# A two-layer image network on one core: early loads and narrower waits at the stage boundaries, edges-only clears, and GpSimd sums over the channel halves in the local attention

## The diff under test

The window part's constants and its first two input chunks are loaded by the non-local part's queue, before the second image's results. The non-local part's TensorE waits for its first weights alone, and for the other weights and the bfloat16 identity only where it uses them. The window part's mean and variance are each taken from one sum of the two channel halves, made by GpSimd, with one matmul call in place of two. The window part no longer waits for its output stores at its end; VectorE does, in the convolution, behind its first copies. The convolution clears the edges of its padded tile, columns 0 to 3 and 67 to 71 of 72, in place of all of it. The flip matrix is loaded at the convolution's start. In the MLP one semaphore counts from 1 instead of 0, with its waits raised by 1. The clear of `band` (L750) stays GpSimd's first work in the window part.

```diff
@@ non-local part: sync
+                else:
+                    for dst, src in constants:
+                        sp.dma_start(dst, src).then_inc(constants_landed, 16)
+                    sp.wait_ge(y_stored, 16 * (GROUPS + 1))
+                    for k in range(2):
+                        sp.dma_start(inputs[:, k], x1[0].rearrange("(k p) n -> p k n", p=P)[
+                            :, :, bass.ts(k, CHUNK)]).then_inc(inputs_landed[k], 16)
@@ non-local part: tensor
-            pe.wait_ge(weights_landed, 16 * LOADS)
-            pe.wait_ge(ident_ready, 1)
+            pe.wait_ge(wqk_landed, 16)
...
                 def project_values(c):
+                    if c == 0:
+                        pe.wait_ge(weights_landed, 16 * LOADS)
...
+                pe.wait_ge(ident_ready, 1)
                 shift_rows(b, 0)
@@ window part: sync
-            for dst, src in ((vec_sb[:], vec), (qkvw_sb[:], qkvw.rearrange("(k p) o -> p k o", p=P)), (bv_sb[:], bv),
-                             (rpb_sb[:], rpb), (ident_sb[:], ident)):
-                sp.dma_start(dst, src).then_inc(weights_landed, 16)
...
-            load(0, 0, 0)
-            load(0, 1, 1)
...
-                sp.wait_ge(o_stored[k], 16 * (TILES // 2) + 1)
@@ window part: gpsimd
             nc.gpsimd.memset(band[:], 0.0).then_inc(band_zeroed, 1)
-            with pool.Fori(0, TILES) as n:
+            def sum_inputs(n, j, k):
+                pool.wait_ge(x_landed[k], 16 * (j + 1))
+                pool.wait_ge(mean_done, n)
+                nc.gpsimd.tensor_tensor(x_sum[:], x_in[:, k, 0], x_in[:, k, 1], ALU.add).then_inc(x_summed, 1)
+
+            def sum_squares(n):
+                pool.wait_ge(squared, n + 1)
+                pool.wait_ge(var_done, n)
+                nc.gpsimd.tensor_tensor(sq_sum[:], sq[:, 0], sq[:, 1], ALU.add).then_inc(sq_summed, 1)
+
+            def attend(n, normalising=True):
...
                 subtract(2)
+                if normalising:
+                    sum_squares(n + 2)
                 subtract(3)
                 for p in range(1, PAIRS):
                     normalise(p)
+            sum_inputs(0, 0, 0)
+            sum_squares(0)
+            sum_inputs(1, 0, 1)
+            sum_squares(1)
+            sum_inputs(2, 1, 0)
+            with pool.Fori(0, TILES // 2 - 2) as j:
+                attend(2 * j)
+                sum_inputs(2 * j + 3, j + 1, 1)
+                attend(2 * j + 1)
+                sum_inputs(2 * j + 4, j + 2, 0)
+            attend(TILES - 4)
+            sum_inputs(TILES - 1, TILES // 2 - 1, 1)
+            attend(TILES - 3)
+            attend(TILES - 2, normalising=False)
+            attend(TILES - 1, normalising=False)
@@ window part: tensor
-            def mean(j, k):
-                pe.wait_ge(x_landed[k], 16 * (j + 1))
-                for kt in range(KT):
-                    last = nc.tensor.matmul(pj[0][:], mean_w[:], x_in[:, k, kt], start=kt == 0, stop=kt == KT - 1)
-                last.then_inc(mean_done, 1)
+            def mean(n):
+                pe.wait_ge(x_summed, n + 1)
+                nc.tensor.matmul(pj[0][:], mean_w[:], x_sum[:], start=True, stop=True).then_inc(mean_done, 1)
             def variance(n):
-                pe.wait_ge(squared, n + 1)
-                for kt in range(KT):
-                    last = nc.tensor.matmul(pj[1][:], mean_w[:], sq[:, kt], start=kt == 0, stop=kt == KT - 1)
-                last.then_inc(var_done, 1)
+                pe.wait_ge(sq_summed, n + 1)
+                nc.tensor.matmul(pj[1][:], mean_w[:], sq_sum[:], start=True, stop=True).then_inc(var_done, 1)
...
-            pe.wait_ge(setup_done, 2)
-            mean(0, 0)
+            pe.wait_ge(setup_done, 1)
+            mean(0)
@@ convolution
+            sp.dma_start(flip_sb[:], flip).then_inc(flip_landed, 16)
...
-            nc.gpsimd.memset(v_ch[:], 0.0).then_inc(padding_done, 1)
+            for edge in (slice(0, GK // 2), slice(GK // 2 - 1 + W, PADW)):
+                nc.gpsimd.memset(v_ch[:, :, :, :, :, edge].rearrange("p s k c b w -> p (s k c b) w"), 0.0).then_inc(
+                    padding_done, 1)
...
             split(0, 0)
             split(1, 1)
+            for k in range(2):
+                dve.wait_ge(o_stored[k], 16 * (B * CHUNKS // 2) + 1)
@@ turn part: sync
-            sp.dma_start(flip_sb[:], flip).then_inc(flip_landed, 16)
```

More of the change, by code:

```diff
@@ L72, in bank_before, with nonlocal_part @@
     return next(i for i in range(j - 1, j - TILES, -1) if SCORE_BANK[i % TILES] == SCORE_BANK[j])
-def nonlocal_part(nc, x, wqk, bqk, wg, wout, vec, ident, x1):
+def nonlocal_part(nc, x, wqk, bqk, wg, wout, vec, ident, x1, constants, constants_landed, inputs, inputs_landed):
     with ExitStack() as ctx:
@@ L116, in nonlocal_part @@
         p_high = probs[:].bitcast(BF16).rearrange("p b (c two) -> p b c two", two=2)[:, :, :, 1]
+        wqk_landed = sem("wqk_landed")
         weights_landed = sem("weights_landed")
@@ L149, in nonlocal_part @@
         y_stored = sem("y_stored")
-        LOADS = 6
+        LOADS = 5
         def step_rows(t, n, r, lo):
@@ L329, in _ @@
         def _(act):
-            for dst, src in ((wqk_sb[:], wqk.rearrange("(k p) o -> p k o", p=P)), (bqk_sb[:], bqk),
-                             (wg_sb[:], wg.rearrange("(k p) o -> p k o", p=P)), (wout_sb[:], wout),
+            act.dma_start(wqk_sb[:], wqk.rearrange("(k p) o -> p k o", p=P)).then_inc(wqk_landed, 16)
+            for dst, src in ((bqk_sb[:], bqk), (wg_sb[:], wg.rearrange("(k p) o -> p k o", p=P)), (wout_sb[:], wout),
                              (vec_sb[:], vec), (ident_sb[:], ident)):
@@ L608, in load_band, with window_part @@
                                  band_landed[s], 16)
-def window_part(nc, x1, qkvw, bv, rpb, vec, ident, v_sb, o_att, taps, band, band_landed):
+def window_part(nc, x1, constants, weights_landed, x_in, x_landed, v_sb, o_att, o_stored, taps, band, band_landed):
     with ExitStack() as ctx:
@@ L620, in window_part @@
         PAIRS = CHUNK // P
[L623 to L627, removed]
+        vec_sb, qkvw_sb, bv_sb, rpb_sb, ident_sb = constants
         mean_w = sb("mean_w", [P, P])
         eps = sb("eps", [P, 1])
-        x_in = sb("x_in", [P, 2, KT, CHUNK])
         xc = sb("xc", [P, KT, CHUNK])
         sq = sb("sq", [P, KT, CHUNK])
+        x_sum = sb("x_sum", [P, CHUNK])
+        sq_sum = sb("sq_sum", [P, CHUNK])
         std = sb("std", [P, CHUNK])
@@ L659, in window_part @@
         ob = [bank("ob0"), bank("ob1")]
-        weights_landed = sem("weights_landed2")
         setup_done = sem("setup_done")
         band_zeroed = sem("band_zeroed")
-        x_landed = [sem("xin_landed0"), sem("xin_landed1")]
+        x_summed = sem("x_summed")
+        sq_summed = sem("sq_summed")
         mean_done = sem("mean_done")
@@ L690, in window_part @@
         v_stored = [sem("v_stored0"), sem("v_stored1")]
-        o_stored = [sem("o_stored0"), sem("o_stored1")]
         LOADS = 5
@@ L862, in step @@
                         pe.wait_ge(centered, 2)
-                    mean(j + k, 1 - k)
+                    mean(m + 1)
                 pe.wait_ge(xn_ready, m + 2)
@@ L1112, in _, with conv_part @@
                 denominators(TILES - 1, p)
-def conv_part(nc, v_sb, taps, band, band_landed, gz):
+def conv_part(nc, v_sb, taps, band, band_landed, gz, o_stored, flip, flip_sb, flip_landed):
     with ExitStack() as ctx:
@@ L1160, in _ @@
                 pool.sem_inc(s, n)
-            nc.gpsimd.memset(v_ch[:], 0.0).then_inc(padding_done, 1)
+            for edge in (slice(0, GK // 2), slice(GK // 2 - 1 + W, PADW)):
+                nc.gpsimd.memset(v_ch[:, :, :, :, :, edge].rearrange("p s k c b w -> p (s k c b) w"), 0.0).then_inc(
+                    padding_done, 1)
         @block.scalar
         def _(act):
-            act.wait_ge(padding_done, 1)
+            act.wait_ge(padding_done, 2)
             with act.Fori(0, GROUPS8 // 2) as j:
@@ L1206, in collect @@
                 nc.vector.tensor_copy(gz[:, bass.ds(4 * n, 4)], conv[s][:]).then_inc(gz_copied, 1)
-            dve.wait_ge(padding_done, 1)
+            dve.wait_ge(padding_done, 2)
             split(0, 0)
             split(1, 1)
+            for k in range(2):
+                dve.wait_ge(o_stored[k], 16 * (B * CHUNKS // 2) + 1)
             with dve.Fori(0, GROUPS8 // 2 - 1) as j:
@@ L1216, in _, with turn_part @@
                 collect(GROUPS8 - 2 + s, s)
-def turn_part(nc, gz, o_att, flip, osum, mlp_loads, mlp_weights_landed):
+def turn_part(nc, gz, o_att, flip_sb, flip_landed, osum, mlp_loads, mlp_weights_landed):
     with ExitStack() as ctx:
-        flip_sb = ctx.enter_context(nc.sbuf_tensor("flip_sb", [P, P], F32))
         turned = [ctx.enter_context(nc.psum_tensor(f"turned{k}", [P, 4, KT, H], F32)) for k in range(4)]
-        flip_landed = ctx.enter_context(nc.semaphore("flip_landed"))
         o_landed = [ctx.enter_context(nc.semaphore(f"o_landed{b}")) for b in range(B)]
@@ L1361, in _ @@
```

(32 more changed lines are left out.)

## The computation

```python
# layer 0: L = 128 * 64 rows of 64
theta, phi, g = (conv1x1(x, w, b) for w, b in (...))
attn = softmax(theta.reshape(B, L, 64) @ phi.reshape(B, L, 64).T)      # per image
x = conv1x1((attn @ g.reshape(B, L, 64)).reshape(B, 128, H, W), w_out, b_out) + x
# layer 1: windows of 8 x 8 pixels, 8 heads of 32 channels
xn = layernorm_over_channels(x) * norm1_g + norm1_b
q, k, v = split(xn @ qkv_w.T + qkv_b);  q = q * 4
out = softmax(q @ k.T + rel_pos_bias) @ v                              # per window and head
gz = depthwise_conv_9x9(v as an image) + gaze_b
x = x + (out + gz) @ proj_w.T + proj_b
x = x + gelu(layernorm(x) @ fc1_w.T + fc1_b) @ fc2_w.T + fc2_b
```

## Baseline

| what | before |
|---|---|
| median of 3 runs | 3415.24 us (3413.06 to 3415.35) |
| profiled execution, its own time / its span | 3420.38 us / 3418.5 us |
| busy: PE, DVE, POOL, ACT | 95%, 67%, 64%, 51% of the span |
| mean granted TensorE clock | 0.98 |
| step of the window part, from one mean (L777) to the next | 21.0 us |
| one mean or variance (L777, L783), 4 matmuls of 128x512 with their overlaps | 1.98 us, 1.88 us |
| POOL sum of two 128x512 float32 tiles, in the MLP (L1371) | 1268 ns each |
| POOL operation on a 128x512 float32 tile in the window part (L755, L761) | 1044 ns each |
| store of a chunk of the attention's output (o_scratch), issue to landing | 3.3 us |
| PE idle before the first window matmul | 15.60 us |

### Its profile

The page is one execution under the profiler, slowest core; times in us unless marked ns, Lnnn a source line. Parts: engine busy times, 40 slices in busy tenths (PEclk is TensorE's granted clock), DMA queues, the critical chain, the costliest instruction groups (busy, mean ns, idle before and its releaser), DMA issues. The chain is left out here.

```text
span 3418.5 us, 93693 instructions
## 1 busy us (share of the span) xinstructions
PE 3247.0 (95%) x35098; PEld 2021.5 (59%) x35456; DVE 2289.6 (67%) x2934; ACT 1732.4 (51%) x2998; POOL 2176.7 (64%) x2409
## 2 busy tenths in 40 slices
PE   7999999999999889999999999969998888999999
PEld 4566666666666546666666666635555886444444
DVE  6888888788886588888888887738776445222222
ACT  7455555555555745555555555535665430333333
POOL 6699999999999669999999999953333000000000
PEclk9999999999999999999999999979999998999999
DMA  2000000000000100000000000032221672010010
GB/s 74 1 8 12 6 6 12 6 6 12 6 6 14 45 2 8 12 6 6 6 12 6 6 12 6 8 86 69 74 74 56 170 208 76 25 37 32 30 37 19
DMA packets 71865, 110.98 MB, mean 32 GB/s; under 512 B 6592, under 2 KB 41920, under 8 KB 71744
## 3 DMA queue, kind: packets, MB, share of 16 engines
q1 hardware_dynamic: 66272, 100.26, 9.8%
q10 hardware_dynamic: 5472, 9.13, 0.8%
HBM read 75.81 MB, written 25.17 MB: 30 GB/s over the span
## 5 line engine op out<-in xcount | busy, mean ns | idle before, releaser
L433 POOL TENSOR_TENSOR p_low<-probs 128x384 bf16<-128x384 f32 x2048 | 1859.4, 931 | 206.2 <-ACT probs L343 127.2
L343 ACT ACTIVATE probs<-sT 128x512 f32<-128x512 f32 x2048 | 1112.4, 595 | 901.3 <-PE sT L200 900.5
L490 DVE TENSOR_REDUCE chunk_max<-s_max 128x1 f32<-128x1024 f32 x960 | 1174.2, 1223 | 365.6 <-PE s_max L190 359.6
L213 PE MATMUL acc<-g_sb,probs 128*128 128x129 bf16 x8192 | 861.9, 221 | 5.1 <-POOL p_low L433 4.4
L215 PE MATMUL acc<-g_sb,p_low 128*128 128x65 bf16 x8192 | 832.6, 193 | 0.0
L213 PEld LDWEIGHTS acc<-g_sb,probs 128*128 128x128 bf16 x8192 | 739.0, 98 | 132.0 <-POOL p_low L433 13.3
L215 PEld LDWEIGHTS acc<-g_sb,p_low 128*128 128x128 bf16 x8192 | 728.9, 98 | 120.4 <-issue 0.6
L200 PE MATMUL sT<-q,kl 128*128 (+1 forms) x2048 | 777.2, 379 | 19.1 <-issue 0.4
L199 PE MATMUL sT<-q,kh 128*128 (+1 forms) x1698 | 645.6, 380 | 0.1
L496 DVE TENSOR_TENSOR p_low<-probs 128x256 bf16<-128x256 f32 x1024 | 541.5, 529 | 61.8 <-ACT probs L343 61.7
L190 PE MATMUL s_max<-kh,q 128*128 128x512 bf16 x1920 | 575.3, 381 | 7.1 <-DVE chunk_max L490 6.8
(11 more groups left out here) (110 smaller groups left out, 2822.0 us busy)
## 6 DMA issues: line engine op xcount, KB each, us to landing
band<-in_taps SPq DMA_DIRECT2D x128, 225.0 KB
x_ring<-in_x SPq DMA_DIRECT2D x16, 512.0 KB, 3.7
x_res<-in_x SPq DMA_DIRECT2D x32, 256.0 KB, 2.8
x_scratch<-y SPq DMA_DIRECT2D x32, 256.0 KB, 2.2
window_x_in<-x_scratch SPq DMA_DIRECT2D x16, 512.0 KB, 3.8
v_sb<-window_vt SPq DMA_DIRECT2D x256, 32.0 KB
o_scratch<-window_o_sb ACTq DMA_DIRECT2D x16, 512.0 KB, 3.3
osum<-o_scratch SPq DMA_DIRECT2D x4, 2048.0 KB, 15.6
```

Source lines behind the costliest of these rows:

```text
L213: nc.tensor.matmul(out, p_high[:, u % 4, cols], g_sb[:, 2 * u + k, :], start=u == 0 and k == 0 and t % 2 == 0, stop=False, skip_group_chec ...
L343: nc.scalar.activation(probs[:, u % 4, k * GROUP:(k + 1) * GROUP], sT[:, SCORE_BANK[j]], ACT.Exp).then_inc(exped, 1)
L433: last = nc.gpsimd.tensor_tensor(p_low[:, u % 4, cols], probs[:, u % 4, cols], p_high[:, u % 4, cols], ALU.subtract)
L490: nc.vector.tensor_reduce(chunk_max[:, p:p + 1], s_max[:].rearrange("p h n -> p (h n)"), X, ALU.max).then_inc(pair_free, 1)
```

## Measured

Run time went down by 0.52%.

| | before | after |
|---|---|---|
| median | 3415.35 us (5 runs, 3413.06 to 3417.66) | 3397.61 us (5 runs, 3394.19 to 3401.42) |
| ratio after / before, 95% interval | | 0.9948 (0.9934 to 0.9963) |
| profiled execution, time / span | 3420.38 / 3418.5 us | 3397.61 / 3395.8 us |

The account below looks back on a forecast made before the run. TensorE was taken as 95% busy, nearly all untouched, so only the boundaries and the window part's step were counted: 4.2 + 1 + 6 + 4.5 + 0.5 = 16 us, so 3399 us, between 3389 and 3408.

Parts of the forecast that it names:

- The step: Window part, each step: halved mean lost, halved variance keeps 0.45 us in each of 14 steps, 6 us in all.
- The kernel's start: Start: TensorE waits for first weights alone, so VectorE's first bias moves from 16.77 to about 12.5 us, 4.2 us.
- The window part's start: First window chunk: GpSimd must sum first and clears the band until 2279.74 us; shorter mean and variance leave 1 us.
- The convolution's start: Convolution's beginning: the store's 3.3 us no longer waited for, an eighth of the 1.9 us clear remains; 4.5 us.
- The turn: At the turn: flip matrix's 2.9 us end against attention-output loads that VectorE needs anyway; one issue less, 0.5 us.
- The rival: Window part: GpSimd's sums delay subtraction, exponential and copies, each of 14 steps grows 1.4 us, 3425 us; chance slower 0.06.

## Afterwards

### Why the prediction held, and where its terms were off

The forecast was 3399 us; 3397.6 was measured, 17.7 us under the kernel before, where 16 were forecast. The direction and the sum were right, the terms less so. That the sum came within 2 us is in part luck: the steps gave 4.5 us more than forecast, the kernel's start 1.6 less, and the others moved by 0.5 or less each.

**Main cause of the gain.** It is the variance of the window part, halved on TensorE by a sum that GpSimd makes, which shortens the steps: 13 of the 16 steps took 276.9 us before and 265.8 after. With the variance alone taken by TensorE from both halves again, they took 276.8 us, and the kernel 3409.4 us. The rest comes from the boundaries: 4.1 us at the convolution's start, 2.6 at the kernel's start, 1.0 in front of the turn, and 0.85 at the window part's start.

**The step, forecast 6 us, measured 10.5 from the first projection to the last store.** The forecast said that the halved mean is lost, and it is: with the mean put back on both halves, 13 steps took 265.2 us, no more than the 265.8 with it halved. TensorE has to wait after it in any case, for ScalarE's affine or for VectorE's centring, some 1.1 us a step. The forecast gave the variance 0.45 us a step, since the next transpose would meet its normalisation, which ended at 2346.05 us and would move 0.3 us later. That was the mis-sized term. It doesn't say from where it counted; the 0.45 us are what is left up to the weight load of the transpose, at 2346.81 us before the change, where the transpose itself began at 2347.24. So there was 1.19 us of room behind the normalisation; GpSimd's sum of the squares took 0.2 of it, and the halved matmuls used 0.87. Over two steps the period fell from 42.65 to 40.82 us, 0.9 a step.

**The kernel's start, forecast 4.2 us, measured 2.6.** VectorE's first bias and ScalarE's first copy did come earlier, the copy by 5.0 us. The step that failed is the tacit one that the lead is kept. TensorE ran ahead of ScalarE and VectorE, whose pace had not changed, idled 4.71 us, and the granted clock averaged 0.59 over the 7 us around it (1.00 in the same work before); four matmuls took 3.78 us in place of 1.98, and the lead shrank to 2.55 us. With the start's waits put back the first exponential went from 89.1 back to 91.7 us. In one of the six kernels that share the early start, the granted clock from 18 to 28 us was 0.83 and not 0.66, and its first exponential came at 88.1 us, where the other five had 89.1 to 89.6. So the gain of 2.6 us is one of 2.0 to 3.5.

**The window part's start, forecast 1 us, measured 0.85.** The reason given was right: GpSimd clears the band tile for 10.8 us before it can make the first sum. Without any sums on GpSimd the same early loads bring the first projection 19.5 us after the non-local part's last store, instead of 30.8. So the two parts of the change spoil each other: the boundary changes without the sums took 3397.7 us, as fast as both together. With the squares alone summed by GpSimd the kernel took 3391.2 us (ratio to before 0.9911, interval 0.9891 to 0.9932, against 0.9948, 0.9934 to 0.9963): 6.4 us less than the change by the medians, 12.6 by the ratios. In the traces, whose spans differ by 5.6 us, the first projection comes 6.1 us sooner after the last store. What the forecast did not see is a second limit behind the clear: when GpSimd's first sums were moved ahead of it, the first projection came 10.6 us earlier, but the third chunk's load stood behind the band's loads and TensorE waited 12.9 us for it.

**The convolution's start, forecast 4.5 us, measured 4.1.** The clear fell from 2.02 to 0.41 us, and the wait for the stores was worth 2.45 us, by a run with it put back (6.41 us from the last store to the first matmul, against 3.96). The forecast named the store's whole 3.3 us and about 1.7 for the clear, which make 5.0, and wrote 4.5 without saying why. The store's share was too large: the 0.97 us that pass between the blocks even without the wait had run beside the store before.

**The turn, forecast 0.5 us, measured 1.0.** The flip matrix's own wait of 2.9 us vanished and 1.0 us came of it, since VectorE waits for the attention's output (14.4 us before, 13.5 after), as the forecast said.

**The rival**, in which GpSimd's sums push the subtractions back and slow the steps, did not come about: the sum of squares took 1.28 us, and the last subtraction and its exponential moved by 0.2 us. The Trainium skill, "GPSIMD Engine Reference", section 3.1, gives about 2.6 cycles an element for such an addition; by that rule 512 elements would take 1.1 us at its 1.2 GHz, an estimate. The trace has 1.26 to 1.28 us, some 0.15 us more.

**What stays open.** From the sixteenth mean to the last output store it took 57.7 to 59.4 us in the five kernels in which GpSimd sums the inputs, and 56.8 to 57.1 in the three in which TensorE takes both halves. Why is not shown. In the changed kernel, with 59.3 us, TensorE was idle there for 2.9 us without a wait that the trace names, and the granted clock was 0.94 in the first half; with the mean on TensorE and the variance still halved it was 56.8 us, 2.0 us and 1.00. The 1.0 us between the first exponential and the non-local part's end, and the convolution's +1.2 us, are within what kernels with the same code there differ by (1.8 and 7.2 us).

### What to carry to other kernels

A halved matmul is worth what the next wait on its engine allows: look at what ends last behind it, and measure the room to the operation's own start, not to its weight load. When work is loaded early, follow the whole chain that it feeds, down to the second and third tile: an unrelated clear at the head of one engine's program, or a queue behind it, can hide all of the gain. Run each half of a combined change alone: here one of the two sums was worth nothing and cost the early loads 6.1 of the 11.3 us by which they could bring the first projection forward.

### What the runs showed of the hardware

An engine that is let go early can lose by it: after 4.71 us of idling, and at a mean granted clock of 0.59, four TensorE matmuls of 128x512 took 3.78 us in place of 1.98, and half of a 5 us lead was gone.

VectorE's conversion of the identity began at 8.34 us and ended at 12.41; in the seven other kernels, the one before among them, it began at 7.93 to 8.25 and ended at 12.41 or 12.42. GpSimd's clear of one row of 8192 elements ended at 12.33 in each. So the conversion's length goes by the end of GpSimd's clear. The Trainium skill, "SBUF — State Buffer", section "SBUF: two separate sides", says that the two engines share a port pair as an exclusive lock: of a VectorE instruction in a two-port mode and a GpSimd one, the one that starts first has the pair for its whole length, and the other blocks. The rows agree, though none shows in which mode VectorE's instructions ran. The same shows at the window part's start: the scaling of a 128x2 tile took 5.08 us before the change, until the band clear ended at 2279.74, and 0.16 us after it, where the constants were there before the clear began.

The MLP's first eight matmuls took 3.67, 5.37 or 6.53 us in eight kernels with the same code there: up to the first fc1 executions differ by up to 3.7 us at this one place, with a mean granted clock of 0.57 in the slowest and 0.70 in the fastest, more than several of the terms above.
